# Attention scores in two row groups of 64 partitions, with row maxima from fewer partial products

## What was changed

Four heads become two slots in two row groups (partitions 0 to 63 and 64 to 127). The six large products of parts (48 rows) and the three small ones (24 rows, with the rows of the maximum) stand in separate tiles. The maxima use the large ones alone. A score is a large matmul plus a small one for each row group, ordered so that neighbours lie in different row groups. Maxima come in 36 full banks of 512 columns a group, two of them ahead of each pair of scores; the mask is added by two matmuls of 64 rows for a whole bank. The product is issued in pieces of at most 256 columns first and the rest. The cut of the maximum into bf16 parts moves from VectorE to GpSimd, ahead of the transposition, and transposed results go through the score banks and ScalarE. The nine row blocks of queries are written to DRAM expanded, as those of the keys are.

The core of the diff (removed lines, which the listing above has, and the steps that only follow suit are left out):

```diff
+ROWG = 2
+SLOTS = HG // ROWG
 GROUPS = B * (H // HG)
 QB = S // P
 CH = 512
 PARTS = 3
 VW = 32
+LARGE = [(0, 2), (1, 1), (2, 0), (0, 1), (1, 0), (0, 0)]
+SMALL = [(1, 2), (2, 1), (2, 2)]
+LROWS = len(LARGE) * HD
+SROWS = len(SMALL) * HD
+MROW = SROWS
+AROWS = LROWS
...
+def pieces(u):
+    _, n = unit_cols(u)
+    return [(0, 256), (256, n)] if n > 256 else [(0, n)]
...
+    for half in range(2):
+        if half:
+            steps += [("past", half, i, s) for i in range(4) for s in range(SLOTS)]
+        steps.append(("across", half, None, None))
+        steps += [("below", half, None, s) for s in range(SLOTS)]
+        steps += [("diagonal", half, None, s) for s in range(SLOTS)]
     return steps
 STEPS = max_steps()
+BANKS = ROWG * len(STEPS)
+LOW_BANKS = ROWG * sum(half == 0 for _, half, _, _ in STEPS)
...
+        items = []
+        for pair in range(SLOTS):
+            goal = min(BANKS, round(BANKS * time[2 * u + pair + 1] / (0.95 * time[-1])))
+            n = min(ROWG, goal - given)
+            items.append(("scores", pair, tuple(range(given, given + n))))
+            given += n
+            if pair == 0 and w not in (0, LAST[0] + 1):
+                items.append(made.pop(0))
+        items += made
...
+    for large, q, kk, n in ((True, "qL", "kL", LROWS), (False, "qS", "kS", SROWS)):
+        for r in range(ROWG):
+            rows = slice(64 * r, 64 * r + n)
+            cols = slice(half * CH, (half + 1) * CH)
+            for dst, dram in ((k[q][par][rows, half, :, :], k[q + "_dram"]), (k[kk][par][rows, :, cols], k[kk + "_dram"])):
+                sp.dma_start(dst, bass.AP(dram.tensor, (g * HG + r) * n * S + half * CH,
+                                          [[S, n], [ROWG * n * S, SLOTS], [1, CH]])).then_inc(loaded[half][par], 16)
...
+                for s, names in enumerate((("qL", "qS"), ("kL", "kS"))):
+                    sp.wait_ge(third_done, 2 * c + s + 1)
+                    for name, runs in zip(names, PLACES[s]):
+                        for row, slot, n in runs:
+                            sp.dma_start(k[name + "_dram"][seq, :, row:row + n, cols],
+                                         parts[(2 * c + s) % 4][:, slot:slot + n, :]).then_inc(stored[s][c % 2], 16)
...
+            def cut_max(n, half):
+                parts = cut[half]
+                pool.wait_ge(joined, n + 1)
+                nc.gpsimd.tensor_tensor(parts[:, :, 0, :], mx[half][:], zero[:], ALU.add).then_inc(chain, 1)
+                pool.wait_ge(chain, 3 * n + 1)
+                nc.gpsimd.tensor_tensor(rest[:], mx[half][:], parts[:, :, 0, :], ALU.subtract).then_inc(chain, 1)
+                pool.wait_ge(chain, 3 * n + 2)
+                nc.gpsimd.tensor_tensor(parts[:, :, 1, :], rest[:], zero[:], ALU.add).then_inc(chain, 1)
+                pool.wait_ge(chain, 3 * n + 3)
+                nc.gpsimd.tensor_tensor(parts[:, :, 2, :], rest[:], parts[:, :, 1, :], ALU.subtract).then_inc(cut_done, 1)
...
+            def max_bank(par, n, at, bank):
+                what, half, i, s = STEPS[n // ROWG]
+                r = n % ROWG
+                if not (isinstance(at, int) and at < RING):
+                    pe.wait_ge(ring_free, at - RING + 1)
+                rows, all64 = slice(64 * r, 64 * r + LROWS), slice(64 * r, 64 * r + 64)
+                q, kk, out = qL[par], kL[par], ring[bank]
+                first = half * CH
+                if what == "past":
+                    last = nc.tensor.matmul(out[:], q[rows, half, s, i * P:(i + 1) * P], kk[rows, s, 0:CH],
+                                            start=True, stop=True)
+                elif what == "across":
+                    for t in range(SLOTS):
+                        last = nc.tensor.matmul(out[:, 256 * t:256 * (t + 1)], q[rows, half, t, 2 * P:3 * P],
+                                                kk[rows, t, first:first + 2 * P], start=True, stop=True)
+                elif what == "below":
+                    nc.tensor.matmul(out[:, 0:P], q[rows, half, s, P:2 * P], kk[rows, s, first:first + P],
+                                     start=True, stop=True)
+                    last = nc.tensor.matmul(out[:, P:CH], q[rows, half, s, 3 * P:4 * P],
+                                            kk[rows, s, first:first + 3 * P], start=True, stop=True)
+                else:
+                    tiles = out[:].rearrange("p (t k) -> p t k", t=4)
+                    mask = k["mask"][all64, :].unsqueeze(1)
+                    nc.tensor.matmul(tiles, k["pick"][all64, 0, :], mask.broadcast_to([64, 4, P]),
+                                     start=True, stop=False, skip_group_check=True)
+                    nc.tensor.matmul(tiles[:, :, 64:P], k["pick"][all64, 1, :], mask[:, :, 0:64].broadcast_to([64, 4, 64]),
+                                     start=False, stop=False, skip_group_check=True)
+                    for b, t in enumerate(POSITIONS):
+                        last = nc.tensor.matmul(tiles[:, b, :], q[rows, half, s, t * P:(t + 1) * P],
+                                                kk[rows, s, first + t * P:first + (t + 1) * P],
                                                 start=False, stop=True, skip_group_check=True)
                 last.then_inc(ring_ready, 1)
...
+            def scores(par, u, s, at, bank, before, after, lead):
                 c, j = UNITS[u]
                 q0, n = unit_cols(u)
+                keys, queries = slice(j * P, (j + 1) * P), slice(q0 - c * CH, q0 - c * CH + n)
+                before()
+                st_wait(at)
+                for r in (1 - lead, lead):
+                    rows = slice(64 * r, 64 * r + LROWS)
+                    nc.tensor.matmul(st[bank][:, r, 0:n], kL[par][rows, s, keys], qL[par][rows, c, s, queries],
+                                     start=True, stop=False, skip_group_check=True)
+                for r in (1 - lead, lead):
+                    rows = slice(64 * r, 64 * r + AROWS)
+                    last = nc.tensor.matmul(st[bank][:, r, 0:n], kS[par][rows, s, keys], qS[par][rows, c, s, queries],
+                                            start=False, stop=True, skip_group_check=True)
+                last.then_inc(st_ready, 1)
+                after()
...
+                lo, hi = pieces(w)[piece]
...
                 for h in range(HG):
+                    made = nc.tensor.matmul(pv[VW * h:VW * (h + 1), off + lo:off + hi], v[par][:, j, h, :],
+                                            prob[w % PBUF][:, h, lo:hi], start=(j == 0 and piece == 0), stop=True,
                                             skip_group_check=True)
...
+                            def one(n):
+                                if n == LOW_BANKS:
+                                    pe.wait_ge(hi_loaded[1 - par], NL * (nth + par + 1))
+                                max_bank(1 - par, n, BANKS * (g + 1) + n, n % RING)
+                            scores(par, u, x, base + at, bank, lambda: [one(n) for n in maxima], lambda: None,
+                                   maxima[-1] % ROWG if maxima else 0)
...
+            def row_max(n, at, bank):
+                what, half, i, s = STEPS[n // ROWG]
+                r = n % ROWG
+                dve.wait_ge(ring_ready, at + 1)
+                to = ways[half]
+                if what == "past":
+                    dst, src = to[:, r, s, POSITIONS.index(i), BY_PAST:BY_PAST + 1], ring[bank][:]
+                elif what == "across":
+                    dst, src = to[:, r, :, POSITIONS.index(2), 0], ring[bank][:].rearrange("p (s k) -> p s k", s=SLOTS)
+                else:
+                    src = ring[bank][:].rearrange("p (t k) -> p t k", t=4)
+                    if what == "diagonal":
+                        dst = to[:, r, s, :, BY_DIAGONAL]
+                    else:
+                        last = POSITIONS.index(1) * WAYS + WAYS - 1
+                        dst = to[:, r, s, :, :].rearrange("p i w -> p (i w)")[:, last:last + 4]
+                nc.vector.tensor_reduce(dst, src, AX.X, ALU.max).then_inc(ring_free, 1)
+            def join_max(half, seen):
+                dve.wait_ge(ring_free, seen)
+                out = mx[half][:].rearrange("p r (s b a) -> p (r s) a b", s=SLOTS, a=2)
+                partial = ways[half][:].rearrange("p r s (a b) w -> p (r s) a b w", a=2)
+                nc.vector.tensor_reduce(out, partial, AX.X, ALU.max).then_inc(joined, 1)
...
```

More of the change, by code:

```diff
@@ L59, in unit_cols @@
     return q0, CH * (c + 1) - q0
+def pieces(u):
+    _, n = unit_cols(u)
+    return [(0, 256), (256, n)] if n > 256 else [(0, n)]
+WAYS = 6
+BY_DIAGONAL, BY_PAST = 3, 4
+POSITIONS = (0, 2, 1, 3)
 def max_steps():
     steps = []
[L65 to L75, removed]
+    for half in range(2):
[4 more added lines that the diff above has]
+        steps += [("diagonal", half, None, s) for s in range(SLOTS)]
@@ L76, in max_steps @@
     return steps
 STEPS = max_steps()
-NSTEP = len(STEPS)
+BANKS = ROWG * len(STEPS)
```

(165 more changed lines are left out.)

319 lines of the change are left out of this document (141 added, 178 removed).

## The program it belongs to

```python
scores = jnp.einsum('bhqd,bhkd->bhqk', q, k) / jnp.sqrt(jnp.float32(HEAD_DIM))
scores = jnp.where(causal, scores, -jnp.inf)
attn = jax.nn.softmax(scores, axis=-1)
ctx = jnp.einsum('bhqk,bhkd->bhqd', attn, v)
...
x = x + attn_a(layernorm(x)); x = x + ffn(layernorm(x))
x = x + attn_b(layernorm(x)); x = x + ffn(layernorm(x))
```

## Baseline

| | before |
|---|---|
| median of 3 runs | 1809.85 us (1809.34 to 1811.36) |
| span of the profiled execution | 1812.0 us |
| TensorE matmul busy | 1525.7 us (84%), 10732 instructions |
| TensorE weight load busy | 849.7 us (47%), 10733 instructions |
| VectorE busy | 1205.3 us (67%) |
| ScalarE busy | 861.0 us (48%) |
| GpSimd busy | 600.7 us (33%) |

### Its profile

One profiled execution on the slowest core, in us unless ns is written; L12 is line 12 of the kernel. 1 busy time (PEld: TensorE's weight loads), 2 busy tenths in 40 slices (PEclk: granted clock), 3 DMA queues, 4 the chain that ended last, 5 costly groups with the idle time before them and its releaser, 6 DMA issues. The chain is left out here.

```text
span 1812.0 us, 37813 instructions
## 1 busy us (share of the span) xinstructions
PE 1525.7 (84%) x10732; PEld 849.7 (47%) x10733; DVE 1205.3 (67%) x3099; ACT 861.0 (48%) x1350; POOL 600.7 (33%) x793
## 2 busy tenths in 40 slices
PE   4599999999998659887377999999999976688871
PEld 2334444444443538777333344444444436487771
DVE  7688888888883862222296888888888838522223
ACT  2336666666666213332252566666666652233323
POOL 5302121111111127777442112121212123377774
PEclk9689999999999759999765899999999986599996
DMA  4831111111110101111365112111111101011115
GB/s 124 251 125 41 40 40 40 40 40 40 40 40 1 36 16 46 46 46 45 83 189 177 28 33 49 34 46 35 45 37 43 27 1 47 12 47 45 46 44 154
DMA packets 119052, 105.02 MB, mean 58 GB/s; under 512 B 18704, under 2 KB 114128, under 8 KB 118736
## 3 DMA queue, kind: packets, MB, share of 16 engines
q1 hardware_dynamic: 108944, 85.08, 17.2%
q0 software_dynamic: 9216, 18.89, 3.8%
q10 hardware_dynamic: 832, 0.33, 0.1%
HBM read 62.56 MB, written 40.89 MB: 57 GB/s over the span
## 5 line engine op out<-in xcount | busy, mean ns | idle before, releaser
L760 DVE TENSOR_REDUCE aa_mx<-aa_ring 128x1 f32<-128x512 f32 (+3 forms) x608 | 369.4, 654 | 65.7 <-PE aa_ring L660 40.5
L760 DVE TENSOR_REDUCE ab_mx<-ab_ring 128x1 f32<-128x512 f32 (+3 forms) x608 | 369.2, 653 | 63.2 <-PE ab_ring L660 39.0
L634 ACT ACTIVATE aa_prob<-aa_st 128x1024 f32<-128x1024 f32 (+3 forms) x384 | 290.6, 809 | 177.8 <-PE aa_st L688 177.3
L634 ACT ACTIVATE ab_prob<-ab_st 128x1024 f32<-128x1024 f32 (+3 forms) x384 | 290.5, 809 | 168.2 <-PE ab_st L688 167.7
L657 PE MATMUL aa_ring<-kT,qT 96*128 96x512 bf16 (+3 forms) x768 | 229.8, 340 | 13.3 <-PEq L321 8.7
L657 PE MATMUL ab_ring<-kT,qT 96*128 96x512 bf16 (+3 forms) x768 | 229.9, 340 | 12.4 <-PEq L321 7.7
L610 POOL TENSOR_SCALAR_AFFINE_SELECT aa_prob<-aa_prob 128x512 f32<-128x512 f32 x128 | 81.3, 635 | 409.7 <-ACT aa_prob L634 409.6
L610 POOL TENSOR_SCALAR_AFFINE_SELECT ab_prob<-ab_prob 128x512 f32<-128x512 f32 x128 | 81.3, 635 | 408.1 <-ACT ab_prob L634 408.0
L688 PE MATMUL aa_st<-qT,kT 99*128 99x512 bf16 (+3 forms) x768 | 179.5, 326 | 3.0 <-ACT aa_prob L634 1.9
L688 PE MATMUL ab_st<-qT,kT 99*128 99x512 bf16 (+3 forms) x768 | 179.7, 327 | 2.0 <-ACT ab_prob L634 1.9
L706 PE MATMUL aa_pv<-aa_prob,v 128*32 128x512 f32 (+3 forms) x1536 | 163.5, 498 | 1.2 <-POOL aa_prob L610 1.0
(11 more groups left out here) (295 smaller groups left out, 2404.5 us busy)
## 6 DMA issues: line engine op xcount, KB each, us to landing
qT<-q_parts SPq DMA_DIRECT2D x192, 96.0 KB
kT<-k_parts SPq DMA_DIRECT2D x192, 96.0 KB
k_parts<-pa_parts SPq DMA_DIRECT2D x16, 256.0 KB, 3.1
w<-in_w SPq DMA_DIRECT2D x2, 2048.0 KB, 11.8
xn_rows<-xn SPq DMA_DIRECT2D x8, 512.0 KB, 3.4
pb_y<-expert_rows SPq DMA_DIRECT2D x16, 256.0 KB, 3.5
k_parts<-pb_parts SPq DMA_DIRECT2D x16, 256.0 KB, 3.1
close_y<-expert_rows SPq DMA_DIRECT2D x16, 256.0 KB, 5.1
```

The lines of the kernel that those rows point to most:

```text
L634: nc.scalar.activation(prob[u % PBUF][:, 2 * pair:2 * pair + 2, 0:n], st[pair][:, :, 0:n], ACT.Exp, scale=SCALE).then_inc(exp_done, 1)
L760: nc.vector.tensor_reduce(dst, ring[bank][:, 0:per * keys].rearrange("p (h k) -> p h k", k=keys), AX.X, ALU.max).then_inc(ring_free, 1)
```

## Measured

The kernel now needs 4.7% more time.

The changed kernel takes 1897.5 us (1892.5 to 1901.6), the kernel before beside it 1810.6 us (1809.3 to 1812.8): a ratio of 1.047, 95% interval 1.045 to 1.050. It is slower by 87 us.

What follows compares the result with a forecast made beforehand. TensorE was taken to bound each group at 29.8 us, VectorE behind at 25.7. From 1809.85 us, minus 60 for the groups, plus 6 for query stores, came 1756; it predicted 1754 us, 8 in 10 within 1700 to 1805.

Steps and rivals of the forecast that it cites:

- side-by-side maxima take 2.0 us off each group: TensorE in the attention groups: net saving 2.0 us a group, 60 us over 15 groups of each layer.
- VectorE needs 36 reductions of 0.641 us, 23.1 us a group, so it lets 27.8 us pass: VectorE in each attention group: 23.1 us of maximum reductions, cut of the maximum gone, so TensorE's 27.8 us can pass.
- 5,100 columns fewer, 2.2 us a group: Maximum matmuls on TensorE: about 17,400 columns count a group with partly overlapping row groups, 5,100 fewer, saving 2.2 us.
- The product in pieces and twice the score matmuls give back some 0.2 us: TensorE in each group: product pieces and doubled score matmuls, of the same paired columns, cost some 0.2 us.
- The stores of the queries cost 3 us a layer: Query stores: five for a chunk instead of one, nine row blocks written for three, estimated at 3 us a layer.
- The strongest way to a slower kernel is that row groups don't overlap: Maxima and scores on TensorE: no overlap at all costs 8.7 us a group, about 2,075 us; slower had 0.13.

## Review

### Why the prediction was wrong

The prediction was 1754 us, faster with a chance of 0.83; measured were 1897 us. It reasoned that TensorE bounds the kernel, that side-by-side maxima take 2.0 us off each group, and that VectorE, with less to do, lets that pass.

**The main cause** is that TensorE, which set the time before, now stands still 3.1 us more in each group of heads, and the columns saved (1.3 us) don't pay for it. The largest part that runs could separate is VectorE's: TensorE and VectorE hold each other up in turns, through the three PSUM banks that carry the maxima. With reductions over half of the keys, and all else equal, the changed kernel fell by 75 us, from 1897 to 1822; the kernel before fell by 21, from 1812 to 1791. In a group amid the first attention that is 2.1 us (32.0 to 29.9) against 0.5 (30.0 to 29.5). So some 50 of the 87 us lost (75 less 21 by the totals, 1.6 us in each of 30 groups) are a hold by VectorE that the kernel before did not have.

The other part stays when VectorE's load is cut: with half reductions in both, the changed kernel still takes 31 us more. By the two traces, which are 29 us apart, some 15 of them lie ahead of the two attentions, 3 in the maxima ahead of the first scores and 11 in the groups. There columns move 1.9 us less a group (24.4 against 26.3), close to the 2.0 us that were predicted, and the array stands still 2.2 us more (5.4 against 3.2): at more round trips to the product's column groups, before the transposition of the cut maximum, and between maxima and scores.

Two stretches of one group of the changed kernel show the hold (columns: stretch, length, busy us and count of PE, PEld, DVE, ACT and POOL, clock, DMA share, GB/s):

```profile
414.11:417.60 3.49, 3.49 (x50) 2.03 (x52) 2.01 (x4) 1.79 (x4) 0.63 (x1) 1.00 0.01 2
419.75:422.44 2.69, 2.48 (x23) 0.74 (x26) 2.67 (x5) 2.05 (x2) 1.67 (x6) 1.00 0.00 0
```

In the first, with maxima of masked (diagonal) tiles, of six matmuls a bank, and the transposition of results, TensorE is busy throughout and VectorE 2.01 of 3.49 us. In the second, where one 512-column matmul makes a whole bank, VectorE is busy 2.67 of 2.69 us and the array stands still 0.7 us. Here is such a wait:

```profile
431.17 3.07 DVE L889 TENSOR_REDUCE aa_ways<-aa_ring 128x1 f32<-128x512 f32 x5
431.26 0.39 PE L744 MATMUL aa_ring<-kL,qL 48*128 48x256 bf16 x2
431.91 0.23 PE L747 MATMUL aa_ring<-kL,qL 48*128 48x128 bf16 x1 [0.25 <-DVE aa_ways L889]
...
432.34 0.64 PE L818 MATMUL aa_pv<-aa_prob,v 128*32 128x256 f32 x8
...
432.91 0.23 PE L747 MATMUL aa_ring<-kL,qL 48*128 48x128 bf16 x1
```

The five reductions run without a pause. TensorE streams two matmuls of 256 columns at 431.26 (0.2 us of columns) and can start the next bank only at 431.91. That the uneven order of the maxima, and not some other trait of the change, makes these waits was read from such stretches; no run changed that order, or the number of banks, by itself.

Step by step:

1. *VectorE needs 36 reductions of 0.641 us, 23.1 us a group, so it lets 27.8 us pass.* This step failed. The sum was a little low: each new reduction reads 512 columns, which took 0.682 us in the kernel before already, and 36 of them make 24.6 us. That still fits into 27.8, but two engines that are each below the group's time on average can still set it in turns. In the changed kernel VectorE is idle 58 us of 260 in its waits for banks and yet holds TensorE up.

2. *5,100 columns fewer, 2.2 us a group.* Mis-sized in this kernel: columns move 25.0 us a group against 26.3, 1.3 us less. With half reductions the same matmuls in the same order took 24.4, so waits for banks cost a part of the overlap. The prediction had seen that one row group's matmuls are all issued before the other's, but took the maxima to come in whole pairs. The plan gives 10 of the 24 pairs of scores a single bank. With whole pairs the kernel took 1870 us, 28 less; columns moved 0.4 us less a group, and the array stood still 0.4 us less. The count also let only the last small matmul of a diagonal bank stand beside the next bank, where the trace has three of four there.

3. *The product in pieces and twice the score matmuls give back some 0.2 us.* This step failed too, mis-sized by far. Six more round trips of TensorE between full-height or row-group matmuls and the product's column groups add 1.0 us of standstill a group. In the kernel before, eight more of them alone cost 54 us, 1.8 us a group. In the changed kernel, where other waits grow in their place, making the product whole gave only 11 us, and with half reductions 8.

4. *The stores of the queries cost 3 us a layer.* Too low, if these stores are the reason: the first attention's maxima start 11.1 us later, the stretch from its last transposition of results to the second's first maximum is 4.3 us longer, and ScalarE waited 16.2 us for stores of parts where it had waited 4.4 us.

5. The wait for GpSimd's cut of the maximum was not in the sum at all. TensorE stood still 0.9 us a group before the transposition of the cut maximum; with that transposition issued one unit later, the kernel took 15 us less.

6. *The strongest way to a slower kernel is that row groups don't overlap.* They do: two diagonal banks of 1,280 columns each, issued in turns, were streamed in 0.56 us, where 2,560 columns in a row would take 1.07 us at 0.417 ns. The kernel was slower for another reason. But with whole pairs, issuing in turns in place of one row group after the other gave only 4 us: 2.2 us a group of columns went, 1.6 us of standstill came, and the maxima ahead of the first scores took 6.4 us longer a layer. With half reductions, whole pairs and turns together gave 22 us. With both the whole product and half reductions the changed kernel only equals the kernel before (1814 us).

The single savings don't add up (11 + 28 + 15 + 75 us is more than the 87 us lost), since each is taken in part by the next wait. Why scores wait more for exponentials once the product is whole was not tried.

### What to carry to other kernels

Before work is taken from the engine that binds, lay the two fullest engines' work side by side over each stretch of the loop, not over its sum: with only a few banks between them, a stretch that is heavy for one can't be counted on to be paid from a stretch that is heavy for the other. Count switches between array layouts as work, and place operations for two row groups in turns in the queue if they are to run at once. If taking away an engine's work changes little, look for the wait that grew in its place before pricing anything else.

### What the runs showed of the hardware

Going from scores to the product's four column groups, no column moves for 92 ns, and back for 98 ns; a product block of 512 columns lasts 998 ns (in the kernel before) and one of 256 lasts 572 ns, from its start to the start of what follows. A round trip cost 0.22 us where TensorE binds (54 us for eight a group). The Trainium skill, TensorEngine Tiling (Array Packing), section Tiling Modes, says that changing the tiling mode, and not just the tile, drains TensorE; the traces agree and give the price.

Row groups overlap only near each other in the queue: with one row group's bank issued whole before the other's, the second diagonal bank began 0.34 us after the first, and both took about 0.9 us in place of 0.56 us in turns. But the starts are not in the order of issue: the second bank's first matmul began at 414.05 us, before three small ones of the first bank (from 414.10 us) that are issued ahead of it. In the first attention of the changed kernel the same shows in 149 of 384 score banks, where the small matmul of one row group starts before the large one of the other, which is issued first. The Trainium skill, TensorE: Matmul & The Clock Gate, section Packing small matmuls — row/col tiling, says that matmuls start and end in program order; for starts in different row groups the trace does not agree.
